# Moving the two passes for rows without edges from VectorE to GpSimd in a two-layer graph attention kernel

## What was changed

The two passes run on GpSimd.

`fix = vsum * nz` and `fix = comb + fix` are issued by GpSimd, with the same operands, shapes and semaphores. Their two entries in `STEPS_AT` go, and the other steps keep their places. GpSimd gets a loop over the blocks in each layer, behind the kernel's branch on a flag.

```diff
-STEPS_AT = ((1, 1.5, 2, 2.5, 3, 4, 4.5, 5, 5.5, 6.5, 7), (1, 2, 2, 4, 4, 4))
+STEPS_AT = ((1, 1.5, 3, 4, 4.5, 5, 5.5, 6.5, 7), (1, 2, 4, 4))
-        def vector_fix(dve, L, b):
+        def pool_fix(pool, L, b):
             H, Wd = L["H"], L["Wd"]
             f4 = fix[:, :, 0:H * Wd].rearrange("p k (h w) -> p k h w", h=H)
-            dve.wait_ge(L["nz_done"], b + 1)
-            dve.wait_ge(L["vsum_ready"], 1)
+            pool.wait_ge(L["vsum_ready"], 1)
+            pool.wait_ge(L["nz_done"], b + 1)
             vs = vsum[:, 0:H * Wd].rearrange("p (o h w) -> p o h w", o=1, h=H).broadcast_to([P, KT, H, Wd])
-            nc.vector.tensor_tensor(f4, vs, nz[:, :, 0:H].unsqueeze(3).broadcast_to([P, KT, H, Wd]),
+            nc.gpsimd.tensor_tensor(f4, vs, nz[:, :, 0:H].unsqueeze(3).broadcast_to([P, KT, H, Wd]),
                                     ALU.mult).then_inc(L["fix_done"], 1)
-        def vector_sum(dve, L, b):
+        def pool_sum(pool, L, b):
             CW = L["H"] * L["Wd"]
-            dve.wait_ge(L["comb_done"], b + 1)
-            dve.wait_ge(L["fix_done"], b + 1)
-            nc.vector.tensor_tensor(fix[:, :, 0:CW], comb[:, :, 0:CW], fix[:, :, 0:CW], ALU.add).then_inc(L["sum_done"], 1)
+            pool.wait_ge(L["comb_done"], b + 1)
+            pool.wait_ge(L["fix_done"], b + 1)
+            nc.gpsimd.tensor_tensor(fix[:, :, 0:CW], comb[:, :, 0:CW], fix[:, :, 0:CW], ALU.add).then_inc(L["sum_done"], 1)
...
-            with pool.Fori(0, NB) as b:
-                pool_rstd(pool, L0["ln1"], KT, b + 1)
+            def factored0():
+                with pool.Fori(0, NB) as b:
+                    pool_fix(pool, L0, b)
+                    pool_sum(pool, L0, b)
+                    pool_rstd(pool, L0["ln1"], KT, b + 1)
+            def general0():
+                with pool.Fori(0, NB) as b:
+                    pool_rstd(pool, L0["ln1"], KT, b + 1)
+            def factored1():
+                with pool.Fori(0, NB) as b:
+                    pool_fix(pool, L1, b)
+                    pool_sum(pool, L1, b)
+            branch(pool, L0, factored0, general0)
             pool_stats(pool, L1, 8)
+            branch(pool, L1, factored1, lambda: None)
...
-                         (vector_evac, vector_combine, vector_fix, vector_sum, vector_rden, vector_result)] + more
+                         (vector_evac, vector_combine, vector_rden, vector_result)] + more
```

## The computation

```python
def layer0(inlayer, inlayer2, adj):
    h = inlayer2 @ W.T + b
    f1, f2 = h @ w1 + b1, h @ w2 + b2
    logits = f1[:, None] + f2[None, :]
    bias = NEG_BIG * (1.0 - (adj > 0))
    return softmax(leaky_relu(logits, 0.01) + bias, axis=-1) @ inlayer

def layer1(h, adj):                    # two heads of 64
    W1h, W2h, W3h = [(h @ W.T + b).reshape(n, 2, 64) for W, b in ...]
    s1, s2 = einsum(W1h, a[:, :64]), einsum(W2h, a[:, 64:])
    e = where(adj == 1, leaky_relu(s1[:, None] + s2[None, :], 0.2), NEG)
    return einsum('ijh,jhc->ihc', softmax(e, axis=1), W3h).reshape(n, 128)

h = relu(layernorm(x)); x = x + layer0(h, inlayer2, adj)
h = relu(layernorm(x)); x = x + layer1(h, adj)
```

## Baseline

| what | value |
|---|---|
| median time (lowest, highest) | 651.5 us (650.91, 655.12) |
| the profiled execution | 654.47 us, span 652.7 us |
| TensorE matmuls busy | 549.7 us (84%) |
| VectorE busy | 566.6 us (87%) |
| ScalarE busy | 524.3 us (80%) |
| GpSimd busy | 25.6 us (4%), 26 instructions |
| mean granted TensorE clock | 0.933 |

### Its profile

One profiled execution on the slowest core, in us unless ns is written; L12 is line 12 of the kernel. 1 busy time (PEld: TensorE's weight loads), 2 busy tenths in 40 slices (PEclk: granted clock), 3 DMA queues, 4 the chain that ended last, 5 costly groups with the idle time before them and its releaser, 6 DMA issues.

```text
span 652.7 us, 17150 instructions
## 1 busy us (share of the span) xinstructions
PE 549.7 (84%) x6463; PEld 506.1 (78%) x6463; DVE 566.6 (87%) x1170; ACT 524.3 (80%) x910; POOL 25.6 (4%) x26
## 2 busy tenths in 40 slices
PE   2985889999999999997667779696996969789694
PEld 2844778888888888886567679696996969689694
DVE  3437999999998999959799999998999999899995
ACT  0837798668595966813599999999999999999991
POOL 2300001010101101010000000000000000000000
PEclk9976999999999999999778989798997979989798
DMA  7804789889898988950665746739396583947700
GB/s 250 284 2 148 239 285 340 274 268 321 278 309 291 299 289 268 321 188 3 251 221 176 219 170 229 253 133 329 119 317 214 173 293 93 372 130 268 247 31 19
DMA packets 78795, 145.44 MB, mean 223 GB/s; under 512 B 3312, under 2 KB 12208, under 8 KB 78512
## 3 DMA queue, kind: packets, MB, share of 16 engines
q1 hardware_dynamic: 73904, 142.72, 65.1%
q10 hardware_dynamic: 4736, 2.36, 1.3%
q0 software_dynamic: 128, 0.00, 0.0%
HBM read 142.94 MB, written 2.13 MB: 222 GB/s over the span
## 4 chain that ended last, share of the span: by engine, by line
PE 38%; ACT 37%; DVE 10%; issue 9%; ACTq 3%; DMA 2%; POOL 0%; DVEq 0%; SPq 0%; POOLq 0%
PE bank L304 36%; ACT sign L215 35%; DVE mask L272 2%; ACT tb L331 2%; ACTq L770 1%; PE bank L557 1%; PE bank L1035 1%; DVE mask L281 1%; DMA featT<-f_rows 1%; ACT xy L551 1%; ACTq L769 1%; DVE edge L255 1%; DVE x L396 1%; DVE xy L544 1%; DMA b<-in_pb 1%
## 5 line engine op out<-in xcount | busy, mean ns | idle before, releaser
L304 PE MATMUL bank<-xy,mask 128*128 128x130 f16 (+1 forms) x6144 | 491.6, 243 | 70.8 <-DVE acc L349 45.9
L304 PEld LDWEIGHTS bank<-xy,mask 128*128 128x128 fp8e4 x6144 | 456.8, 100 | 105.5 <-issue 74.6
L215 ACT ACTIVATE sign<-f1bc,nfc 128x512 int8 (+1 forms) x512 | 339.0, 805 | 1.9 <-DMA featT<-f_rows 1.9
L215 ACT ACTIVATE sign<-featT,nfc 128x512 int8 (+1 forms) x224 | 157.2, 890 | 0.0
L272 DVE TENSOR_TENSOR mask<-edge,sign 128x512 int32<-128x512 int32 x192 | 126.5, 687 | 18.9 <-ACT sign L215 17.4
L281 DVE TENSOR_TENSOR mask<-edge,mask 128x512 int32<-128x512 int32 x192 | 126.5, 687 | 0.3
L331 ACT ACTIVATE tb<-bank,uvcur 128x130 f32<-128x130 f32 (+1 forms) x96 | 39.9, 504 | 66.4 <-PE bank L304 66.4
L255 DVE TENSOR_SCALAR edge<-raw 128x2048 int8<-128x2048 int32 x64 | 78.2, 1223 | 0.0
L258 DVE TENSOR_SCALAR edge<-raw 128x2048 int8<-128x2048 int32 x64 | 78.2, 1222 | 0.0
L349 DVE SCALAR_TENSOR_TENSOR acc<-bank,uvcur,tb 128x130 f32<-128x130 f32 (+1 forms) x96 | 32.9, 393 | 17.9 <-ACT tb L331 17.9
L432 POOL TENSOR_TENSOR rstd<-vare,mhalf 128x4 f32<-128x4 f32 (+1 forms) x12 | 21.6, 1797 | 257.4 <-DVE vare L415 257.1
(11 more groups left out here) (99 smaller groups left out, 195.1 us busy)
## 6 DMA issues: line engine op xcount, KB each, us to landing
raw<-in_adjT SPq DMA_DIRECT2D x128, 1024.0 KB, 5.6
x<-in_x ACTq DMA_DIRECT2D x4, 512.0 KB, 11.5
featT<-in_inlayer2T SPq DMA_DIRECT2D x4, 512.0 KB, 11.7
result<-x SPq DMA_DIRECT2D x8, 256.0 KB, 2.4
f1bc<-f_rows SPq DMA_DIRECT2D x1, 1792.0 KB, 10.2
featT<-f_rows SPq DMA_DIRECT2D x1, 1792.0 KB, 14.1
f1bc<-f_rows SPq DMA_DIRECT2D x1, 256.0 KB, 4.3
featT<-f_rows SPq DMA_DIRECT2D x1, 256.0 KB, 6.5
```

What stands on the lines that cost most here:

```text
L215: last = nc.scalar.activation(sign_of(L, g, hh)[:, j * IB:(j + 1) * IB], f1bc[hh][:, bass.ds(b * IB, IB)], ACT.Sign, bias=nfc[:, G * g + j ...
L304: mm = nc.tensor.matmul(to, mask_of(L, g, kind, hh)[:, c], v[:, t, hh, kind, :, :], start=begin and (H == 1 or kind == 0), stop=end, skip_ ...
```

## Expected

The prediction took TensorE to bound layer 0 and ScalarE layer 1, not VectorE. It summed 651.5 + 0 inside the layers + about 1.5 at their ends to 653.0 us, range 650.5 to 657.0.

## Timing with the edit

New time over old: 1.0072, so slower.

The changed kernel took 658.26 us (median of 7, 655.76 to 658.63), the kernel before in the same comparison 653.2 us (7 runs, 650.91 to 655.12). The ratio is 1.0072 with a 95% interval of 1.0049 to 1.0095, which is 3.2 to 6.2 us slower. Its profiled execution took 658.32 us, with a span of 656.5 us, 3.8 us longer than the span before.

What follows compares the result with a forecast made beforehand.

Steps and rivals of the forecast that it cites:

- work moved: Per block, two passes of 0.69 us leave VectorE, 22 us over 16 blocks; nearly nothing of it expected in the time.
- latency added: Inside a layer the reciprocal must wait for GpSimd, at an estimated 1 to 3 us for each pass.
- The layers' ends: After each layer's last block nothing covers the passes: 0.5 to 1 us more, twice, about 1.5 us in the sum.
- No gain inside the layers: TensorE never idle in layer 0, ScalarE sets the pace in layer 1, so VectorE's relief adds 0 to the sum.
- an earlier emptying of the banks: Layer 1, where TensorE stands still about 6 us per block: VectorE's 1.4 us recovered in half the blocks gives 646 us.
- What GpSimd does to VectorE inside the layers: VectorE may wait 0 to 3 us per block for GpSimd, mostly absorbed by idle time, saved 1.4 us and rings.
- The evidence for the contention: GpSimd's power took 1.99 us with VectorE busy, 1.01 with it nearly idle, so GpSimd was said to suffer beside VectorE.

## Review

### Why the prediction was wrong

The forecast was 653.0 us in a range of 650.5 to 657.0, likeliest within 1%. The time was 658.26 us, 0.72% above the kernel before: within 1%, but outside the range. Some 1.7 us of the distance is the base, since the kernel before took 653.2 us in the longer comparison and 651.5 when the forecast was made. The forecast's step from before to after was 1.5 us, and 4.7 were measured. Had the base been 653.2, the same range would have reached 658.7 and held the time, but by luck: most of the loss is a thing that the forecast did not have.

**The main cause, missed altogether: the order of work at the end of layer 0.** The sum had terms for work moved and latency added, and none for what the shorter list of steps does to a table that counts its entries. After layer 0's last block the kernel works through the list once more and starts the first values of layer 1, which VectorE makes from TensorE's projections, behind step number 8. That was the variance of the layer norm, and the values filled VectorE's wait for GpSimd's power. With two steps gone, number 8 is the ReLU: VectorE idles for the power, and the values come 2.7 us later. TensorE, which stood still for 5.04 us instead of 1.40, then ran at half its clock for a time (a granted clock of 0.50 instead of 1.00, and 2.10 us instead of 1.14 for the same eight matmuls), so that VectorE waited for it as well. In the trace VectorE's new waits are 1.14 us for the power and 1.32 us for TensorE. With that order alone put into the old kernel and both passes left on VectorE, it took 656.48 us against 653.23, and the stretch from the last test for zero denominators in layer 0 to the next layer's inputs grew from 14.87 to 17.52 us. With the order alone mended in the changed kernel it took 655.27 us instead of 658.26. So some 3 of about 5 us lost are this. How those 3 us split between the two waits was not tried.

**The layers' ends: right in kind, somewhat small in size.** After each layer's last block nothing covers the passes; the forecast took two of an estimated 1.2 us, the first beside VectorE's step that combines two halves, and so 0.5 to 1 us more at each end. The passes took 1.43 and 1.28 us, and VectorE's reciprocal waited 2.37 us for them. The end of layer 1 grew by 0.92 us, and with the order mended the end of layer 0 by 1.16 us. With the order mended and the last block's passes back on VectorE as well, the kernel took 652.91 us, against 655.27 with them on GpSimd: these two ends are the other 2 us, where the forecast's total had 1.5.

**No gain inside the layers: right.** The forecast read TensorE's 145.00 of 145.00 busy us in layer 0 and ScalarE's 236.80 of 240.00 in layer 1 as the limits. With both passes left out at the 14 inner block ends the kernel took 652.91 us against 653.23. That an earlier emptying of the banks might give 646 us, the forecast's way to a faster time, falls with it: that kernel took 17 us of work off VectorE, and nothing came of it.

**What GpSimd does to VectorE inside the layers: the wrong effect was priced.** The forecast expected VectorE to wait up to 3 us per block for GpSimd's result. It waited at only one of the 14 inner block ends, the first; the trace has three such waits, 7.1 us in all, there and at the two layers' ends. The forecast counted 3.3 us from the zero test to the reciprocal. In a block of layer 0 they were 5.4 us, because the masks between had grown, and GpSimd's passes were done after 3.2. What came instead is that VectorE's own edge masks, made for TensorE in every unit, ran longer beside the passes. The time taken off VectorE was 32 passes of 0.69 us, 22 us. The masks of the whole kernel grew from 126.5 to 141.4 us on one line and from 126.5 to 130.9 on the other, 19.3 us. So VectorE's load hardly fell, from 566.6 to 566.1 us. (A pass of 0.69 us takes only 0.6 us of VectorE's time, as the next instruction starts before it ends: 0.60 us from the start of one pass to the start of the next instruction in the kernel before. So the 32 passes were about 19 us of load.) It cost nothing: with these stretched masks at the 14 inner block ends and the last block's passes on VectorE, the time was 652.91 us, that of the kernel before. VectorE had the slack for it, as the kernel without the inner passes shows from the other side.

**The evidence for the contention was misread.** The power of -0.5 took 1.99 us inside layer 0 and 1.01 us after it, and the forecast called VectorE nearly idle in the second case. It was not: it was running the values from 300.51 us on. Where VectorE really stood still, in the changed kernel at the end of layer 0, the power took 1.02 us, so the values beside it cost it nothing. They read PSUM and one SBUF operand, the masks two SBUF operands. What differed was the kind of VectorE's instruction, and that points at the masks: 1.99 us beside them, twice the 1.02 us alone. The Trainium skill says as much ("GPSIMD Engine Reference", section 1, Specifications): the two engines share SBUF interfaces, with contention when VectorE's instruction has two SBUF inputs or runs in a two-port mode. For two inputs this trace agrees, with masks of 1.53 and 1.77 us beside a pass and 0.68 otherwise. Not every overlap stretched a mask: beside the power inside layer 0, which started after the first of them, the masks took 0.67 us, and it was the power that took twice its time.

### What to carry to other kernels

When a diff takes entries out of a list, look for everything that addresses the list by number, and check in the timeline that what was overlapped still is: here an untouched `8` cost more than the moved work. Here 14 of 16 block ends gave nothing for work taken from an engine that was not the limit, while the slower engine's latency was paid at the two ends where the steps run one after another, so move such passes only in the loop, if at all. And price a move between VectorE and GpSimd with the work that will run beside it: here 32 passes, about 19 us of VectorE's load, came back as 19 us of longer masks.

### What the runs showed of the hardware that was not expected

- VectorE's two-input masks of 0.68 us took 1.53 and 1.77 us beside GpSimd's passes of 1.43 and 1.54 us. GpSimd suffered less: its addition took 1.54 us beside a mask and 1.28 with VectorE waiting. The masks ended 0.54 and 0.55 us after the pass that was running when they began (156.02 after 155.48, and 157.71 after 157.16), as if most of a mask's 0.68 us had to wait for the pass's end.
- At the end of layer 0 TensorE's granted clock was 1.00 through stops of 1.40 and 2.32 us (the kernel before, and the changed kernel with the values back in place). It fell to 0.50 with stops of 5.04 us (the changed kernel) and 4.12 us (the kernel before with the order alone), and in the changed kernel eight matmuls took 2.10 us instead of 1.14.
- The same pass takes about twice as long on GpSimd: 1.43 and 1.28 us against 0.69 for 516 fp32 elements per partition. The Trainium skill's factor ("GPSIMD Engine Reference", section 4.1, Engine selection) is also about 2 for two-input operations; this trace agrees. The multiplication always began beside VectorE's combine, so its 1.43 us may hold a wait.
- The first of GpSimd's 16 multiplications took 4.36 us, against a median of 1.43, and the masks beside it were not stretched. The timeline of the kernel after:

```profile
96.42 4.36 POOL L374 TENSOR_TENSOR comb_fix<-vsum,nz 128x516 f32<-128x516 f32 x1 [60.27 <-DVE nz L361]
96.84 0.68 DVE L281 TENSOR_TENSOR mask<-edge,mask 128x512 int32<-128x512 int32 x1
...
99.19 0.68 DVE L281 TENSOR_TENSOR mask<-edge,mask 128x512 int32<-128x512 int32 x1
```

It ended 0.91 us after the last of these masks (100.78 after 99.87). The ordinary multiplication of 1.43 us also ended 0.91 us after the combine that it began beside (155.48 after 154.57). That fits a pass held back by VectorE's instructions with two SBUF inputs, the first time by all of them up to 99.87. But between 98.13 and 99.19 no such instruction ran, it was not tried, and it is not shown why the first one alone was held so long.

It stood so in the other two kernels with GpSimd passes as well (4.357 us each). VectorE's reciprocal waited 2.37 us for it in the first block, and the total did not show it: one of those two kernels took 652.91 us, the time of the kernel before.
